# Attention scores of a decoder layer: contraction over the 32 rows of a head pair instead of all 128

**Trace summary.** The page is one execution under the profiler, slowest core; times in us unless marked ns, Lnnn a source line. Parts: engine busy times, 40 slices in busy tenths (PEclk is TensorE's granted clock), DMA queues, the critical chain, the costliest instruction groups (busy, mean ns, idle before and its releaser), DMA issues.

```text
span 266.7 us, 4361 instructions
## 1 busy us (share of the span) xinstructions
PE 237.2 (89%) x1503; PEld 174.5 (65%) x1503; DVE 206.9 (78%) x630; ACT 126.1 (47%) x227; POOL 96.2 (36%) x116
## 2 busy tenths in 40 slices
PE   7999979697989778999997989999979989799991
PEld 2554838353466446877863767878648988679980
DVE  0398798979989897998998689989986886682114
ACT  3444579956678727105855495446634120011100
POOL 8600133332905430432334204469511082110821
PEclk9999997979999997999999899999999999999998
DMA  5797000000000003200000033000000610007001
GB/s 159 250 351 211 2 0 0 1 2 0 0 2 1 2 0 94 86 2 1 4 0 0 2 76 142 1 2 0 2 0 0 182 41 0 2 0 200 20 0 39
DMA packets 10207, 12.54 MB, mean 47 GB/s; under 512 B 1821, under 2 KB 9418, under 8 KB 9674
## 3 DMA queue, kind: packets, MB, share of 16 engines
q1 hardware_dynamic: 10186, 12.27, 15.1%
HBM read 11.18 MB, written 1.09 MB: 46 GB/s over the span
## 4 chain that ended last, share of the span: by engine, by line
DVE 46%; PE 43%; issue 5%; POOL 2%; ACT 2%; POOLq 0%; DVEq 0%
PE MU L1196 9%; PE MG L1196 7%; DVE top L706 5%; DVE work L711 5%; DVE negm L785 4%; PE SA L1124 4%; PE SA L1209 3%; DVE stats L807 3%; PE AV L1044 3%; DVE kmask L776 3%; DVE pre L844 3%; POOL rstd L406 2%; DVE adj L722 2%; PE AV L1155 2%; PE MG L1079 2%
## 5 line engine op out<-in xcount | busy, mean ns | idle before, releaser
L529 ACT ACTIVATE wgu_expo_silu<-ST,cexp 128x512 f32<-128x512 f32 x64 | 42.2, 688 | 21.6 <-PE ST L1141 20.0
L421 POOL TENSOR_TENSOR wd_hid<-hid,cb 128x256 f32<-128x256 f32 x40 | 28.1, 729 | 58.4 <-DMA cb<-comb_dram 36.3
L785 DVE TENSOR_REDUCE negm<-SA 128x2 f32<-128x512 f32 x64 | 41.3, 683 | 2.5 <-PE SA L1124 2.4
L385 POOL TENSOR_TENSOR qs<-qs,qm 128x512 f32<-128x512 f32 x11 | 14.3, 1299 | 60.3 <-DVE qm L756 60.3
L1139 PE MATMUL ST<-q,kmask 128*128 128x256 bf16 x128 | 31.8, 280 | 2.5 <-ACT wgu_expo_silu L529 1.9
L1141 PE MATMUL ST<-mT,sel 128*128 128x256 bf16 x128 | 31.5, 277 | 0.0
L557 ACT ACTIVATE wgu_expo_silu<-MG 128x512 f32<-128x512 f32 x20 | 12.0, 598 | 40.7 <-PE MG L1196 40.6
L406 POOL TENSOR_TENSOR rstd<-vare,halfneg 128x2 f32<-128x2 f32 (+1 forms) x16 | 10.4, 652 | 47.5 <-DVE vare L812 47.5
L706 DVE MAX8 top<-work 128x8 f32<-128x256 f32 x72 | 26.8, 414 | 0.0
L1124 PE MATMUL SA<-kmask,q 128*128 128x512 bf16 x64 | 23.6, 403 | 3.2 <-DVE negm L785 3.1
L871 DVE TENSOR_TENSOR hid<-MU,wgu_expo_silu 128x512 f32<-128x512 f32 x20 | 13.8, 689 | 16.2 <-PE MU L1196 15.9
(11 more groups left out here) (206 smaller groups left out, 521.3 us busy)
## 6 DMA issues: line engine op xcount, KB each, us to landing
cb<-comb_dram SPq DMA_DIRECT2D x4, 1152.0 KB, 6.4
x_sb<-in_x_dram SPq DMA_DIRECT2D x2, 512.0 KB, 5.1
wgu_expo_silu<-in_L_ffn_w_gate_dram SPq DMA_DIRECT2D x1, 1024.0 KB, 9.0
wgu_expo_silu<-in_L_ffn_w_up_dram SPq DMA_DIRECT2D x1, 1024.0 KB, 7.2
wd_hid<-in_L_ffn_w_down_dram SPq DMA_DIRECT2D x2, 512.0 KB, 5.8
out_dram<-yo SPq DMA_DIRECT2D x8, 128.0 KB, 6.1
wqkv_avT_attn<-in_L_attn_W_qkv_dram SPq DMA_DIRECT2D x1, 512.0 KB, 5.2
ctx_sb<-in_ctx_dram SPq DMA_DIRECT2D x2, 128.0 KB, 5.4
```

Source lines behind the costliest of these rows:

```text
L421: ins = pool.tensor_tensor(hid[:, 2 * f + i, :], hid1[:, n % RING, i, :], cb[:, e, :], ALU.mult)
L529: release(act.activation(expo[:, h % ER, :, :], src[:, :].rearrange("p (t s) -> p t s", t=QT), ACT.Exp, scale=cexp[:, 0:1]), ("st", b, h))
L785: release(dve.tensor_reduce(negm[:, t, h:h + 2], src[:, :].rearrange("p (h s) -> p h s", h=2), AX.X, ALU.max, negate=True), ("s", b, i))
```

**Old kernel.**

- measured time, median of 3: 271.6 us (270.67 to 272.4)
- span of the profiled execution: 266.7 us
- busy: PE, DVE, ACT, POOL: 237.2, 206.9, 126.1, 96.2 us
- share of the chain that ended last: DVE 46%, PE 43%, ACT 2%

**Computes.**

```python
qkv = jnp.einsum('bsh,hf->bsf', x, W_qkv)          # q, k, v: [B, 16, S, 16]
q8, q_scale = act_quant(q); k8, k_scale = act_quant(k)   # rounded to float8_e4m3
scores = jnp.einsum('bhqd,bhkd->bhqk', q8, k8) * (q_scale * k_scale) / sqrt(16)
attn = softmax(scores); v8, v_scale = act_quant(v)
out = jnp.einsum('bhqk,bhkd->bhqd', attn, v8) * v_scale
x = layernorm(x + out @ W_out + b_out)
```

**Modification.** Keys are masked only for even and for odd heads (`parity`, two copies instead of sixteen, written by VectorE alone). A head pair is picked by its strip of 32 rows of both operands. The selector and the maxima are repeated in each of the four strips, since the second matmul reads 32 rows too. Heads are scored in the order 0, 2, 1, 3 within a group of four, two at a time in different strips and different banks, and the matmuls of the two alternate. ScalarE writes no masked keys any more. The selector is now built small by GpSimd and copied out wide.

```diff
+    ROW = 2 * HD
+    ORDER = [4 * g + j for g in range(NH // 4) for j in (0, 2, 1, 3)]
-        kmask = sb("kmask", [P, 2, NH, S], BF16)
+        kmask = sb("kmask", [P, 2, 2, KC, S], BF16)
@@ gpsimd
-            pool.affine_select(out=sel[:], in_=sel[:], compare_op=ALU.not_equal, fill=1.0, base=0,
-                               pattern=[[-1, NH], [0, P]], channel_multiplier=1).then_inc(const_step, 1)
...
+            for i in range(HG):
+                pool.wait_ge(const_step, 6 + i)
+                pool.affine_select(out=sels[:], in_=sels[:], compare_op=ALU.not_equal, fill=1.0, base=-i * NH,
+                                   pattern=[[-1, NH]], channel_multiplier=1).then_inc(const_step, 1)
+            pool.wait_ge(const_step, 6 + HG)
+            pool.tensor_copy(sel[:, :, :], sels[:, :].unsqueeze(2).broadcast_to((P, NH, P))).then_inc(consts, 1)
@@ scalar
-            def spread_keys(b, g, first=0, last=HG):
...
-                for h in range(first, last):
-                    act.activation(kmask[:, b % 2, g * HG + h, :], k8[:, g, :], ACT.Copy,
-                                   scale=headmask[:, h:h + 1]).then_inc(km_done[g], 1)
@@ vector
-            def spread_keys(b, g, first, last):
+            def spread_keys(b):
...
-                for h in range(first, last):
-                    dve.tensor_scalar(kmask[:, b % 2, g * HG + h, :], k8[:, g, :], headmask[:, h:h + 1], None,
-                                      ALU.mult).then_inc(km_done[g], 1)
+                for i in range(2):
+                    dve.tensor_scalar(kmask[:, b % 2, i, :, :], k8[:, :, :], parity[:, i:i + 1], None,
+                                      ALU.mult).then_inc(km_done, 1)
...
-                dve.tensor_copy(mparts[:, :, 0:NH], negm[:, :, :]).then_inc(mparts_done, 1)
+                copies = mparts[:, :, :].rearrange("p t (r x) -> p t r x", x=ROW)
+                whole = negm[:, :, :].unsqueeze(2).broadcast_to((P, QT, P // ROW, NH))
+                dve.tensor_copy(copies[:, :, :, 0:NH], whole).then_inc(mparts_done, 1)
                 dve.wait_ge(mparts_done, 2 * b + 1)
-                dve.tensor_tensor(mparts[:, :, NH:2 * NH], negm[:, :, :], mparts[:, :, 0:NH], ALU.subtract).then_inc(mparts_done, 1)
+                dve.tensor_tensor(copies[:, :, :, NH:2 * NH], whole, copies[:, :, :, 0:NH], ALU.subtract).then_inc(mparts_done, 1)
@@ tensor, query_scores
-                    end_fill(pe.matmul(dst[:, :], q8[:, b % 2, g, t * P:(t + 1) * P], kmask[:, b % 2, h:h + 2, :],
-                                       start=True, stop=True), ("s", b, i))
+                    rows = slice(ROW * hp, ROW * (hp + 1))
+                    end_fill(pe.matmul(dst[:, :].rearrange("p (h s) -> p h s", h=2), q8[rows, b % 2, g, t * P:(t + 1) * P],
+                                       kmask[rows, b % 2, :, g, :], start=True, stop=True), ("s", b, i))
@@ tensor, key_scores
-            def key_scores(b, h):
+            def key_scores(b, n):
 
-                dst = begin_fill(pe, ("st", b, h))
-                for t in range(QT):
-                    pe.matmul(dst[:, t * S:(t + 1) * S], kmask[:, b % 2, h, t * P:(t + 1) * P], q8[:, b % 2, h // HG, :],
-                              start=True, stop=False)
-                    ins = pe.matmul(dst[:, t * S:(t + 1) * S], sel[:, h, :], mT[:, b % 2, :], start=False, stop=True)
-                end_fill(ins, ("st", b, h))
+                pair = ORDER[n:n + 2]
+                dsts = [begin_fill(pe, ("st", b, h)) for h in pair]
+                for t in range(QT):
+                    for h, dst in zip(pair, dsts):
+                        at = ROW * (h // 2 % (P // ROW))
+                        pe.matmul(dst[:, t * S:(t + 1) * S], kmask[at:at + ROW, b % 2, h % 2, h // HG, t * P:(t + 1) * P],
+                                  q8[at:at + ROW, b % 2, h // HG, :], start=True, stop=False)
+                    for h, dst in zip(pair, dsts):
+                        at = ROW * (h // 2 % (P // ROW))
+                        ins = pe.matmul(dst[:, t * S:(t + 1) * S], sel[at:at + ROW, h, :], mT[at:at + ROW, b % 2, :],
+                                        start=False, stop=True)
+                        if t + 1 == QT:
+                            end_fill(ins, ("st", b, h))
@@ order of VectorE's masking
-            spread_keys(0, 0, 0, 4)
+            spread_keys(0)
...
             rounders(1, 0)
+            spread_keys(1)
             row_maxima(0, 10, NSF)
...
-            row_maxima(1, 0, 4)
-            spread_keys(1, 1, 0, HG)
-            row_maxima(1, 4, 8)
+            row_maxima(1, 0, 8)
...
-                if b == 0:
-                    spread_keys(b + 2, 0, 0, HG)
+                if second:
+                    spread_keys(b + 2)
```

More of the change, by code:

```diff
@@ L85, in decoder_layer @@
         headmask = sb("headmask", [P, HG])
+        parity = sb("parity", [P, 2])
+        sels = sb("sels", [P, NH], BF16)
         sel = sb("sel", [P, NH, P], BF16)
@@ L211, in decoder_layer @@
         for b in range(B):
-            for h in range(NH):
-                plan(("st", b, h), ("ST0", "ST1")[h % 2])
+            for n, h in enumerate(ORDER):
+                plan(("st", b, h), ("ST0", "ST1")[n % 2])
             plan(("av", b, 0), "AV0")
@@ L283, in decoder_layer @@
         quantized = [sem(f"quantized_{n}") for n in "qkv"]
-        km_done = [sem(f"kmask{g}_done") for g in range(KC)]
+        km_done = sem("kmask_done")
         sums_done = sem("rounder_sums_done")
@@ L357, in _ @@
             pool.memset(headmask[:], 1.0).then_inc(const_step, 1)
-            pool.memset(sel[:], 0.0).then_inc(const_step, 1)
+            pool.memset(sels[:], 0.0).then_inc(const_step, 1)
             pool.wait_ge(const_step, 4)
@@ L364, in _ @@
                                pattern=[[-HD, HG]], channel_multiplier=1).then_inc(const_step, 1)
-            pool.affine_select(out=sel[:], in_=sel[:], compare_op=ALU.not_equal, fill=1.0, base=0,
-                               pattern=[[-1, NH], [0, P]], channel_multiplier=1).then_inc(const_step, 1)
-            pool.wait_ge(const_step, 6)
+            pool.wait_ge(const_step, 5)
             pool.affine_select(out=headmask[:], in_=headmask[:], compare_op=ALU.is_ge, fill=0.0, base=HD - 1,
-                               pattern=[[HD, HG]], channel_multiplier=-1).then_inc(consts, 1)
-            pool.affine_select(out=sel[:], in_=sel[:], compare_op=ALU.not_equal, fill=1.0, base=-NH,
-                               pattern=[[-1, NH], [0, P]], channel_multiplier=1).then_inc(consts, 1)
+                               pattern=[[HD, HG]], channel_multiplier=-1).then_inc(const_step, 1)
             pool.memset(ones[:], 1.0).then_inc(consts, 1)
             pool.memset(v8[:], 1.0).then_inc(consts, 1)
-            pool.memset(mparts[:], 0.0).then_inc(consts, 1)
+            for i in range(HG):
[4 more added lines that the diff above has]
+            pool.tensor_copy(sel[:, :, :], sels[:, :].unsqueeze(2).broadcast_to((P, NH, P))).then_inc(consts, 1)
             pool.memset(halfneg[:], -0.5).then_inc(const_step, 1)
-            pool.wait_ge(consts, 9)
-            pool.wait_ge(const_step, 7)
+            pool.wait_ge(consts, 7)
+            pool.wait_ge(const_step, 7 + HG)
             sums = [0]
@@ L396, in on_grid @@
                     if kind == 1:
-                        for g in range(KC):
-                            pool.wait_ge(km_done[g], HG * b)
+                        pool.wait_ge(km_done, 2 * b)
                     dst = q8[:, b % 2] if kind == 0 else k8[:, :, :]
@@ L508, in values_out @@
                 release(act.copy(vraw[:, 2 * n:2 * n + 2, :], src[:, :].rearrange("p (t c) -> p t c", t=2)), ("v", n))
-            def spread_keys(b, g, first=0, last=HG):
[L512 to L516, removed]
-                for h in range(first, last):
-                    act.activation(kmask[:, b % 2, g * HG + h, :], k8[:, g, :], ACT.Copy,
-                                   scale=headmask[:, h:h + 1]).then_inc(km_done[g], 1)
             def exponentials(b, first, last):
-                for h in range(first, last):
+                for n in range(first, last):
+                    h = ORDER[n]
                     src = full(act, ("st", b, h))
@@ L585, in _ @@
             context_qk(1)
-            act.wait_ge(km_done[0], 4)
-            spread_keys(0, 0, 4, HG)
             similarities(2)
-            spread_keys(0, 1, 0, 4)
             scale_qkv(1, 1)
-            spread_keys(0, 1, 4, HG)
             similarities(3)
@@ L598, in _ @@
             weights_out(3)
[L599 to L603, removed]
+            for n in range(4, NWG):
                 weights_out(n)
@@ L652, in _ @@
                     act.copy(x2high[:, :, :], src).then_inc(xhigh_done, 1)
-                if second and b > 0:
-                    spread_keys(b + 2, 0, 0, 4)
                 act.wait_ge(rarg_done, 2 * (b + 1))
```

(29 more changed lines are left out.)

**Effect.** Run time went up by 3.2%.

| | before | after |
|---|---|---|
| measured, median of 4 | 272.0 us (270.67 to 273.23) | 278.6 us (277.07 to 282.75) |
| ratio, 95% interval | | 1.032 [1.018, 1.046] |
| span of the profiled execution | 266.7 us | 281.0 us |
| busy: PE, DVE, ACT, POOL | 237.2, 206.9, 126.1, 96.2 us | 240.3, 206.3, 108.2, 94.0 us |
| chain that ended last: PE, DVE, ACT | 43%, 46%, 2% | 59%, 25%, 5% |

The kernel became slower: by 2.4% from median to median, by 3.2% in the ratio given, whose interval holds both; 261 to 272 us had been forecast.

The account below looks back on a forecast made before the run. Bound by VectorE (46% of the chain) and TensorE (43%) in turn. Gains of 1, 1, 2, 1 and 1.5 us, less 0.5 us for wider maxima and 1 us for pair waits, about -5 us: 266.5 us, range 261 to 272 us.

Parts of the forecast that it names:

- one place of four: Chain places counted as gains: 1 us at ScalarE's masks, 1 and 2 us at VectorE's, 1 us in the first stage.
- three places with masks: Masking on the chain, 1.59 us on ScalarE, 1.65 and 3.72 us on VectorE: 1, 1 and 2 us back.
- the first stage: First stage of the kernel: 1 us counted back, beside the masking places.
- Two masks: VectorE masking: two instructions of 512 columns should take about 0.8 us when nothing disturbs them.
- The waits of the pairs: Score stages: each pair waits about 0.5 us for its fill, free where ScalarE has slack; 1 us counted as loss.
- strongest way to end slower: Waits put ScalarE on the path in all four score stages, TensorE idling to a lower clock: 275 us; slower 0.10.
- 14 us off TensorE by overlap: Key-score matmuls on TensorE: row strips overlap and save some 14 us, most of it slack behind VectorE's chain.
- query scores in neighbouring strips: Query scores that follow each other in different strips: 1.5 us back.

**Why the prediction was wrong.**

**The main cause.** 266.5 us was predicted and 278.6 us measured (272.0 before). Two parts of the change each turn a gain into a loss. With the new masks but score matmuls on all 128 rows, one bank at a time, the kernel ran at 0.984 of the kernel before (medians 265.5 and 269.1 us). Filling both score banks together raised that to 1.020; contracting over 32-row strips, one bank at a time, raised it to 1.023; both together are the change, 1.032 (1.024 from median to median). Either alone costs about 4% of the run (1.020/0.984 and 1.023/0.984), and they don't add up: with one of them there, the other adds about 1%, which is within the intervals. The kernels on all 128 rows leave out the separation of the heads of one parity; their matmuls are as many and stream as many columns.

**The masks gained at one place of four.** The prediction took 1, 1 and 2 us off the chain at three places with masks and 1 us more in the first stage. The kernel that kept all but pairs and strips gained 1.6%, with 0.4 to 2.9% as the interval (it also kept the wider maxima and the new order of heads). The 3.72 us of masks on the chain after the second layer norm of sequence 0 became 1.63 us, the 2 us that were counted, and the stage from there to the next maxima took 27.13 instead of 30.88 us (at a clock of 1.00 against 0.94). Two masks were put at 0.8 us when nothing disturbs them and took 1.43 to 1.63 us; GpSimd ran beside them each time, and single ones took 0.34 to 1.37 us. The first stage did not gain: with all scores on 128 rows and both banks filled together it took 55.04 us against 53.55 us before. On its chain 1.59 us of masks on ScalarE gave way to 1.62 us on VectorE, which now writes all masks of sequence 1 there; before, 1.65 us of them stood in the first score stage. The chain of the kernel after (start us, duration us):

```profile
50.28 1.62 DVE kmask L756 x2
```

The first score stage, from which they are gone, was no shorter with 128 rows and one bank at a time (19.61 against 19.57 us, at a clock of 0.85 against 0.91).

**The waits of the pairs were counted as slack.** The prediction saw that a pair fills both score banks and that ScalarE then empties both, put 0.5 us on a pair, and counted 1 us in all, since ScalarE had slack. The size of a wait was about right: on 128 rows ScalarE waited 40.0 us for key scores with both banks filled together and 22.8 us with one at a time, 0.54 us more for each of 32 pairs. That this falls into slack was the error: each of the four score stages grew by 1.8 to 3.0 us over the same kernel with one bank at a time, 8.7 us together where 1 us was counted, at a full clock. The prediction's strongest way to end slower had these waits in all four stages, at 275 us; its chance for slower was 0.10. ScalarE's idle time was no reserve: exponentials come in groups that wait for VectorE and for copies, and within a group the two banks had let them run without a gap (four in 2.66 us; after, two in 1.27 us and then 1.19 us of waiting, at the lower clock).

**Strips were counted as a gain and are a cost here.** The prediction took 14 us off TensorE by overlap, called most of it slack, and counted 1.5 us for query scores in neighbouring strips. The overlap is there: the Trainium skill, TensorE: Matmul & The Clock Gate, Part 3, states that matmuls in different strips run at the same time, and the traces agree, with key-score busy time down from 63.3 to 38.3 us. What was missed is what stands between them. Query scores stand between weight transposes and expert matmuls on 128 rows, and the transposes plus one query score took 0.90 us instead of 0.66. In the expert stage of sequence 0 two query scores do overlap, and still eight expert matmuls with two of them take 2.25 us after and took 2.16 us before. These are the timelines of TensorE in that stage, before and then after:

```profile
115.83 0.59 PE L1124 MATMUL SA<-kmask,q 128*128 128x512 bf16 x2
116.26 1.89 PE L1196 MATMUL MU<-x2T,xT_ctxT_qkcT_wgT_wuT 128*128 128x256 f32 x8
117.99 0.38 PE L1124 MATMUL SA<-kmask,q 128*128 128x512 bf16 x1
```

```profile
115.50 0.39 PE L1107 MATMUL SA<-kmask,q 32*128 32x512 bf16 x2
115.82 1.99 PE L1186 MATMUL MG<-x2T,xT_ctxT_qkcT_wgT_wuT 128*128 128x256 f32 x8
117.75 0.39 PE L1107 MATMUL SA<-kmask,q 32*128 32x512 bf16 x2
```

Cutting the query scores alone to 32 rows, with the rest of the kernel before, gave 1.041 of its time. No run kept key scores in strips with query scores on 128 rows.

**The clock was a companion.** It was named as part of the strongest way to end slower, and after the change it was at 0.51 from 54 to 74 us and 0.67 from 74 to 94 us (before: 0.93 and 1.00). With pairs on 128 rows the clock was full in the score stages and the ratio still 1.020, so the pairs cost without it. With extra matmuls added to the change the clock was back at 1.00 from 74 us on and the kernel still ran at 1.025; but these are some 10 us of added work by estimate (48 matmuls, 0.22 us from one start to the next), so this run does not say how much of the change's loss is the clock. With strips one bank at a time it was at 0.53 in the first score stage, which took 22.55 us against 19.61 us on 128 rows. The expert stage of sequence 1 took 34.49 us there against 31.70 us, at a mean clock of 0.95 in both, so a part of the strips' loss needs no lower clock. How the 4% divide between row changes and the clock was not separated by a run.

**Why the two losses don't add up.** A paired fill takes about 0.44 us in strips and 0.87 us on 128 rows at the full clock, since half of it overlaps. In the score stages of sequences 2 and 3, where the clock was full, the changed kernel needed 21.05 and 20.83 us, like the kernel before (20.95 and 20.88), while pairs on 128 rows needed 22.81 us in both. In the profiled execution the whole loss of the change lies in the two earlier score stages (23.42 against 19.57 and 26.90 against 20.31 us), the setup (57.04 against 53.55 us) and the expert stage of sequence 1 (34.50 against 31.42 us). How much of the 6.6 us in the second of these score stages stands in a run of the median time is not shown; with extra matmuls and the clock full there it took 23.13 us. In the expert stage TensorE was busy 31.4 instead of 30.0 us and idle 3.1 instead of 1.4 us. Its longest wait is for VectorE's maxima:

```profile
168.88 0.39 PE L1107 MATMUL SA<-kmask,q 32*128 32x512 bf16 x1 [1.70 <-DVE negm L765]
```

The clock is not what this stage lost by: its mean was 0.95 in it before and after. The same wait was 0.77 us before and 1.03 us with the same masks on 128 rows. VectorE now writes 1.63 us of masks at the start of this stage that ScalarE wrote before; what lengthened the wait was not tested.

**What to carry to other kernels.**

Before two outputs share a fill, ask which engine was emptying one while the other filled: two banks that are claimed together are one bank, and an engine that is idle in the mean can still be the one that a stage waits for. A matmul on fewer rows should be priced with its neighbours: where it alternates with work on all rows, time the pair of them, since what overlap gives back in 0.2 us pieces the two changes can take. When a change has several parts, the two-by-two of the doubtful ones shows a gain that the whole hides: here what was left without them was worth 1.6%.

**What the runs showed of the hardware that was not expected.**

- Going from 128 rows to 32 and back cost 0.24 us, with four transposes on one side and one 32-row matmul on the other.
- The granted clock stayed at its lower level much longer when 32-row matmuls were mixed in, even with TensorE nearly always busy: 0.62 in the mean over 20 us with 19.81 us busy, against 0.93 with 17.68 us busy in the kernel before (0.80 to 1.00 in the kernels with all scores on 128 rows).
- Extra matmuls that raised the clock from 0.67 to 1.00 over 20 us of a score stage did not bring the time back (1.025 against 1.032, with intervals that overlap; the extra matmuls are themselves work for TensorE).
